# A vision tower with a mixture of experts on one core: what the turns of TensorE wait for, and attention slots written out instead of looped

## The chip, the core and the metric

The kernel runs on one core of a Trainium2 chip. The metric is the device time of one execution in microseconds (us): before the change 2462.65 us, the median of three runs (2461.75 to 2462.87). A core has a matrix engine (TensorE, PE in the profile, with its weight loads as PEld), a vector engine (VectorE, DVE), a scalar engine (ScalarE, ACT), a general engine (GpSimd, POOL) and an engine that starts transfers (SyncE, SP). Each runs its own list of instructions in order; they meet only at semaphores.

## The reference, cut to what matters

```python
h = x.reshape(b, s, f) @ tokW + pe                   # 8 images, 1024 tokens of 128
h = concatenate([cls_tok, h])                        # 1025 rows
h = h + attention1(layernorm(h))                     # 8 heads of 16, softmax over 1025 keys, output projection
x1 = layernorm(h, ln1); x = h + attention2(x1)       # the same again, with other weights
x2 = layernorm(x, ln2)                               # 8200 rows
gate_v, gate_i = top_k(softmax(x2 @ wr), 2)          # 64 experts, two for each row, capacity 512
y = gelu(buf @ w1 + b1) @ w2 + b2                    # buf: each expert's rows, scattered by gate_i and rank
out = h' + sum of the two y of each row, times gate_v
```

Sixteen attentions (8 images, two layers each) come first, then 64 experts.

## The kernel before, in words

**Slots.** Each attention is one slot, numbered n = 0 to 15; k = n mod 4. A slot has 64 steps t (head h = t // 8, chunk of keys c = t % 8). In every step PE issues two matmuls of maxima for the head two further on (line 601, `maxima`; for the last two heads they belong to the next attention), two matmuls of scores (line 627, `scores`), and eight products of probabilities and values (line 637, `values`). DVE reduces the maxima of the step (line 1122), ACT takes the exponential of the scores (line 1050). The row maximum of a head goes by `turn_maxima` through PE (line 618), ACT (line 954) and an SP transfer back into the stacked queries.

**Turns.** Everything else that TensorE computes is a turn: a short piece that fills one PSUM bank and is read out by exactly one engine, DVE or ACT. There are 27 to 48 turns in a slot, placed at fixed steps by the tables `STEP` and `EARLY`: `tm*` and `tv*` (maxima and values of a head), `FINISH` (the end of the attention before), `EMBED` and `PREPARE` (embedding, transposed normed rows nt0, nt1, ntc, projections q0, k0, q1, k1, v0, v1, the class row's qc, ck, cc, vc, cq0, cq1, pt, co, cf of the next one), `ROUTE` (the router). PE raises `xfull` after each turn, and the engine that reads the bank raises `xfree`.

**Banks.** Scores and turns share three banks (`BANKS = 3`) as a ring in the order of `bank_order`: (t,0), (t,1), then the turns of step t, and so on. `held_by` names who had the bank three places back, and `bank_free` (line 577) waits for its reader: on `exp` for a score, on `xfree` for a turn. `turn` (line 569) waits, ahead of that, until all earlier turns have been read. Maxima have four banks of their own, 3 to 6, the last of which, `psM`, `warm` also writes.

**Prologue.** Ahead of slot 0 the first attention is prepared with `z = Outside(-1)`: the 17 turns e0, e1, nt0, q0, k0, nt1, q1, k1, ntc, qc, ck, cc, vc, v0, v1, cq0, cq1 one after another with nothing between them but `warm`, matmuls on constants (after e1 forty, after q0, k0, q1, k1 and qc four each, after most of the others one or two). When k1 has been read, SP starts to stack queries and keys (`stack(0)`, `stack(1)`: 14 transfers each), and the first maxima wait for stack 0. Sixteen steps of maxima (two heads) follow, with tm0, pt, co and cf among them, and then slot 0. There `bank_free` waits for all 21 turns of the prologue.

**Loop.** `slots` (line 387) is called by all five engines. Slots 0 and 1 are written out, slots 2 to 13 are a hardware loop of three rounds with four slots in each, slots 14 and 15 are written out. Inside the loop each wait on a count that grows with n compares with a register. The loop jumps back after slot 5 and after slot 9.

After slot 15 come a tail with its own semaphores (the last router) and the experts, whose loops stay as they are.

Of the kernel before, what the change touches and what calls it, by code (L numbers as in the profile page):

```python
# [7 lines left out]
ALU = mybir.AluOpType  # L8
# [145 lines left out]

class Slot:


    def __init__(self, pair, k, prev=True, nxt=True, done=False):
# [6 lines left out]
        if prev:  # L165
            self.base = before * pair + (sum(len(c) for c in CYCLE[:k]) + len(PROLOGUE) + len(FIRST) - len(CYCLE[0]))
        else:
            self.base = len(PROLOGUE)

# [23 lines left out]
class Outside(Slot):  # L193


    def __init__(self, n):
        self.n, self.start = n, n < 0
        self.names = PROLOGUE if n < 0 else TAIL
        self.base = 0 if n < 0 else Slot(B // 2 - 1, 3).base + len(LAST)
        self.pair, self.k = (0, -1) if n < 0 else (B // 2, 0)  # L200
        self.prev, self.nxt = n >= 0, n < 0
# [5 lines left out]
def build(nc, x, cls_tok, pe, tokW, wq1, wk1, wv1, bq1, bk1, bv1, wo1, bo1,  # L207
# [3 lines left out]
    with ctx:  # L211
# [141 lines left out]
        class Turn:  # L353
# [14 lines left out]
            xfull xfree stk0 stk1 stk2 stk3 mrow0 mrow1 p1 p1u mr p2 exp av avs pd pe ut  # L368
            st ln lnlink bothlink biased hi qclink ohr ohp bd cm ce cmk ctx x2 gd ge tok rlink consts ohs runlink oh scat sidx gated rden x2g pcs normg normn x2f res resd0 resd1
# [16 lines left out]

        def slots(eng, slot):
# [3 lines left out]
            with eng.Fori(0, B // 2 - 1) as r:  # L391
# [22 lines left out]
        def _(sp):  # L414
# [27 lines left out]
            def stack(p, z=None):  # L442
# [3 lines left out]
                if z is not None:  # L446
                    sp.wait_ge(s["xfree"], z.turn("k1") + 1)
# [8 lines left out]
            def maxima_rows(z, h, name):  # L456

                sp.wait_ge(s["xfree"], z.turn(name) + 1)
# [44 lines left out]
            sp.wait_ge(s["xfree"], z.turn("k1") + 1)  # L503
# [63 lines left out]
        def _(pe_):  # L567

            def turn(z, name):

                v = z.turn(name)
                if later(v):
                    pe_.wait_ge(s["xfree"], v)
                if not isinstance(z, Outside):
                    bank_free(z, name)

            def bank_free(z, what):

# [69 lines left out]
            def prepare(z, name):  # L648
# [21 lines left out]
                elif name == "qc":  # L670
                    pe_.matmul(psX[:, 0:1], wq[:, a, :], nT[:, 0, 0:1], start=True, stop=True)
                    mm = pe_.matmul(psX[:, 1:2], wk[:, a, :], nT[:, 0, 0:1], start=True, stop=True)
                elif name in ("q0", "q1", "k0", "k1"):
                    i = int(name[1])
                    mm = pe_.matmul(psX[:, :], (wq if name[0] == "q" else wk)[:, a, :],
                                    nT[:, 1 + 4 * i:5 + 4 * i, :].rearrange("p c s -> p (c s)"),
                                    start=True, stop=True)
                elif name == "ck":
                    pe_.wait_ge(s["bd"], j + 1)
                    keys = bdp[:, 1, :, :].rearrange("p i h -> p (i h)").unsqueeze(1).broadcast_to(  # L680
# [15 lines left out]
                elif name in ("cq0", "cq1"):  # L696
                    i = int(name[2])
                    cs = slice(512 * i, 512 * i + 512)
                    pe_.matmul(x.heads, bdp[:, 0, 0, :], kh[:, cs], start=True, stop=False)
# [7 lines left out]
                elif name == "co":  # L707
                    for r in range(2):
# [3 lines left out]
                elif name == "cf":  # L712
                    pe_.wait_ge(s["cmk"], j + 1)
# [4 lines left out]
            def finish(z, name):  # L718
# [13 lines left out]
                elif name in ("o0", "o1"):  # L732
                    for c in range(4):
# [4 lines left out]
            def route(z, name):  # L738
# [88 lines left out]
            pe_.wait_ge(s["xfree"], z.base)  # L827
# [112 lines left out]
        def _(act):  # L940
# [9 lines left out]
            def turn_maxima(z, n, h, name):  # L950
# [3 lines left out]
                act.activation(mT[:, h % 2, :], Turn(z, name).m, ACT.Copy).then_inc(s["xfree"], 1)  # L954
# [5 lines left out]
            def prepare(z, name):  # L960
# [18 lines left out]
                if name in ("nt0", "nt1", "ntc"):  # L979
# [10 lines left out]
                    ins.then_inc(s["xfree"], 1)  # L990
# [9 lines left out]
                elif name in ("v0", "v1"):  # L1000
                    i = int(name[1])
                    act.activation(vt[:, w, 4 * i:4 * i + 4, :, 0:C], x4.rearrange("p c (h e) -> p c h e", h=H),
                                   ACT.Copy).then_inc(s["xfree"], 1)
                elif name == "vc":
                    act.activation(vcb[:, w, :], psX[:, 0:D], ACT.Copy).then_inc(s["xfree"], 1)
                elif name in ("cq0", "cq1"):
                    i = int(name[2])
                    act.activation(pc[:, 512 * i:512 * i + 512], x.heads, ACT.Copy).then_inc(s["xfree"], 1)
                elif name == "cf":
                    act.activation(clc[:, w:w + 1], x.col, ACT.Identity,  # L1010
                                   bias=bv[:, 0:1] if a == 0 else 0.0).then_inc(s["xfree"], 1)

            def finish(z, name):
# [3 lines left out]
                               bias=bv[:, 0:1] if (z.k - 1) % 4 // 2 == 0 else 0.0).then_inc(s["xfree"], 1)  # L1017

            def route(z, name):
# [14 lines left out]
                act.activation(dst, src, ACT.Copy).then_inc(s["xfree"], 1)  # L1034
# [73 lines left out]
        def _(dve):  # L1108
# [26 lines left out]
            def split_values(z, n, w, h, name):  # L1135
# [5 lines left out]
                                  Ut[:, :, h, :].rearrange("p (j i) e -> p j i e", i=2), ALU.add).then_inc(s["xfree"], 1)  # L1141

            def weigh(z, name):
                dve.wait_ge(s["xfree"], z.turn(name) + 1)
# [17 lines left out]
            def prepare(z, name, link):  # L1162
                j = z.n + 1
                a, w = (z.k + 1) % 4 // 2, (z.k + 1) % 2
                if name.startswith("stat1"):
                    part = "abc".index(name[5])
                    if part == 0:
                        dve.wait_ge(s["xfree"], z.turn("e1") + 1)
                    statistics(hb[:, w], 0 if z.start else 2 * z.n + 1, part)
                    return  # L1170
                if name == "cmaxa":

                    dve.wait_ge(s["xfree"], z.turn("cq0") + 1)
                    dve.tensor_reduce(csc[:, 1:2], pc[:, 0:512], AX_X, ALU.max)
                    return
                if name == "cmaxb":
                    dve.wait_ge(s["xfree"], z.turn("cq1") + 1)
# [8 lines left out]
                if name in ("e0", "e1"):  # L1186
                    i = int(name[1])
                    if i == 0:
                        if later(z.pair) or z.k == 3:
# [4 lines left out]
                                      ALU.add).then_inc(s["xfree"], 1)  # L1194
                elif name == "qc":
                    dve.tensor_scalar(qkc[:, 0:1], psX[:, 0:1], bq[:, 0:1] if a == 0 else 0.0, None, ALU.add)
                    ins = dve.tensor_scalar(qkc[:, 1:2], psX[:, 1:2], bk[:, 0:1] if a == 0 else 0.0, None, ALU.add)
                    ins.then_inc(s["xfree"], 1)
                    dve.wait_ge(s["xfree"], z.turn(name) + 1)
# [5 lines left out]
                elif name in ("q0", "q1", "k0", "k1"):  # L1205
# [6 lines left out]
                                             hi[:, cs].bitcast(F32), ALU.add, ALU.subtract).then_inc(s["xfree"], 1)  # L1212
                elif name == "ck":
                    dve.tensor_reduce(mxu[:, w, :, :, 1], psX.rearrange(
                        "p (c r i h) -> p r h c i", c=NC, i=2, h=H)[:, 0], AX_X, ALU.add).then_inc(s["xfree"], 1)
                elif name == "cc":
                    dve.tensor_copy(csc[:, 0:1], x.heads[:, 0:1]).then_inc(s["xfree"], 1)
# [644 lines left out]
```

## Time and profile before

| | |
|---|---|
| median of three runs | 2462.65 us |
| the profiled execution | 2467.48 us |
| its span, first to last instruction | 2465.8 us |
| slot 0 begins | at 80.2 us |
| slots 0 to 15 | 80.2 to 1883.8 us |
| tail | to about 1940 us |
| experts and output | to 2465.8 us |

Times of rows are microseconds from the start of the span. An idle time in square brackets is that of the engine just before the instruction, with what ended it; "issue" is a wait that nothing in the profile explains. One instruction comes once at the end of every slot: ACT's copy of the class row's result (line 1010, turn cf, step 63). The distance between two such rows is the length of the slot between them, so it serves as a ruler.

### The profile page before, as it was taken

To read this page: it belongs to the slowest core of one execution; us is meant where nothing else is said; L and a number is where in the kernel's file an instruction comes from. 1 tells how busy PE (TensorE), PEld (TensorE's weight loads), DVE (VectorE), ACT (ScalarE), POOL (GpSimd) and SP (SyncE) were. 2 spreads that over 40 slices of the span, in tenths; PEclk is the share of its full clock that TensorE was granted. 3 is DMA by queue.
4 is the path that set the end of the run, shared out by engine and by line. 5 is a ranking of instruction groups with operands and counts; after the bars stand their busy time and mean duration, and the time that the engine had idled before them with its cause. 6 is when DMAs were issued, how large, how long until landed. Compare 5 with 4: busy or idle time off the path is not lost. (4 is left out here: it accounts for less than half of the span.)

```text
span 2465.8 us, 57908 instructions
## 1 busy us (share of the span) xinstructions
PE 2274.0 (92%) x18187; PEld 1270.3 (52%) x18187; DVE 1904.5 (77%) x3605; ACT 1573.9 (64%) x3213; POOL 826.8 (34%) x1142
## 2 busy tenths in 40 slices
PE   7999999999999999999999999999998599999992
PEld 3444444444443444444444444444444499999992
DVE  3888888898887888888788898988895355666565
ACT  2577777777777777777777777778775144344440
POOL 2133121243422041534020334421024355556552
PEclk8799999999999999999999999999999799999996
DMA  2253512222221212131212222221212144344446
GB/s 56 47 144 105 122 30 43 50 37 61 34 46 34 40 39 49 37 55 33 49 36 46 43 40 50 35 44 28 35 21 65 58 125 134 118 125 138 140 120 236
DMA packets 116543, 169.26 MB, mean 69 GB/s; under 512 B 32231, under 2 KB 68203, under 8 KB 116288
## 3 DMA queue, kind: packets, MB, share of 16 engines
q1 hardware_dynamic: 95488, 130.37, 24.0%
q0 software_dynamic: 20800, 35.67, 4.4%
q8 instruction: 139, 2.28, 0.4%
q14 instruction: 116, 0.95, 0.1%
HBM read 70.61 MB, written 60.04 MB: 53 GB/s over the span
## 5 line engine op out<-in xcount | busy, mean ns | idle before, releaser
L1122 DVE TENSOR_REDUCE mxu<-ps 128x1 f32<-128x1024 f32 x1024 | 1237.5, 1217 | 151.7 <-PE ps L601 141.7
L1050 ACT ACTIVATE pr<-ps 128x512 f32<-128x512 f32 x2048 | 1107.8, 594 | 315.8 <-PE ps L627 291.8
L627 PE MATMUL ps<-qst,kst 64*128 64x512 f32 x2048 | 785.5, 458 | 12.2 <-DVE kl L1211 6.4
L601 PE MATMUL ps<-kst,qst 64*128 64x512 f32 x2048 | 765.8, 453 | 31.3 <-DVE mxu L1122 22.6
L637 PE MATMUL psV<-pr,vt 128*32 128x256 f32 x8192 | 659.4, 394 | 0.0
L601 PEld LDWEIGHTS ps<-kst,qst 64*128 64x128 f32 x2048 | 311.9, 188 | 324.0 <-DVE mxu L1122 154.6
L627 PEld LDWEIGHTS ps<-qst,kst 64*128 64x128 f32 x2048 | 325.4, 186 | 45.5 <-ACT pr L1050 24.5
L637 PEld LDWEIGHTS psV<-pr,vt 128*32 128x32 f32 x8192 | 162.0, 108 | 344.8 <-issue 249.2
L1673 POOL TENSOR_TENSOR Ut<-vcb,Ut 128x128 f32<-128x128 f32 x128 | 53.1, 418 | 751.8 <-ACT Ut L948 751.5
L1790 POOL DMA_INDIRECT shares<-hb,oidx x256 | 257.1, 1004 | 83.5 <-issue 83.5
L919 PE MATMUL ps<-ctxT,pr 128*128 128x128 f32 x2048 | 240.7, 276 | 1.2 <-DMA ctxT<-in_w 1.0
L919 PEld LDWEIGHTS ps<-ctxT,pr 128*128 128x128 f32 x2048 | 235.3, 192 | 5.7 <-DMA ctxT<-in_w 3.1
L1103 ACT ACT_TABLE_LOAD x32 | 41.1, 1283 | 299.5 <-PE ps L911 299.5
L1516 DVE CAST kh<-ps 128x512 fp32r<-128x512 f32 x64 | 44.0, 687 | 200.9 <-PE ps L901 200.8
L1103 ACT ACTIVATE pr<-ps,b1t 128x512 f32<-128x512 f32 x256 | 157.2, 693 | 1.4 <-PE ps L911 0.3
L909 PE MATMUL ps<-kh,qh 128*128 128x512 f32 x256 | 116.3, 454 | 5.6 <-DVE ql L1522 4.3
L910 PE MATMUL ps<-kh,ql 128*128 128x512 f32 x256 | 102.7, 401 | 0.0
L911 PE MATMUL ps<-kl,qh 128*128 128x512 f32 x256 | 102.5, 400 | 0.0
L909 PEld LDWEIGHTS ps<-kh,qh 128*128 128x128 f32 x256 | 79.5, 311 | 15.8 <-ACT pr L1103 15.2
L966 ACT ACTIVATE N<-hb,sm 128x128 f32<-128x128 f32 x144 | 67.0, 489 | 28.4 <-POOL sm L1612 21.1
L910 PEld LDWEIGHTS ps<-kh,ql 128*128 128x128 f32 x256 | 80.9, 316 | 0.3
L911 PEld LDWEIGHTS ps<-kl,qh 128*128 128x128 f32 x256 | 79.8, 312 | 0.4
(330 smaller groups left out, 2586.5 us busy)
## 6 DMA issues: line engine op xcount, KB each, us to landing
slots_in<-zero POOLq DMA_DIRECT2D x64, 264.0 KB, 3.6
N<-slots_in SPq DMA_DIRECT2D x64, 264.0 KB
qst<-qh SPq DMA_DIRECT2D x256, 64.0 KB
kst<-kh SPq DMA_DIRECT2D x256, 64.0 KB
nT<-in_w SPq DMA_DIRECT2D x64, 256.0 KB, 2.9
ctxT<-in_w SPq DMA_DIRECT2D x64, 256.0 KB
shares<-zero POOLq DMA_DIRECT2D x36, 256.0 KB
qst<-ql SPq DMA_DIRECT2D x128, 64.0 KB
```

The lines of the kernel that those rows point to most:

```text
L601: pe_.matmul(ps[:, BANKS + 2 * (t % 2) + i, :], qst[half, p, c * P:(c + 1) * P], kst[half, p, 512 * i:512 * i + 512], start=True, stop=Tru ...
L627: pe_.matmul(ps[:, z.bank((t, i)), :], kst[half, p, c * P:(c + 1) * P], qst[half, p, 512 * i:512 * i + 512], start=True, stop=True).then_i ...
L637: mm = pe_.matmul(psV[32 * j:32 * j + 32, 0:256], vt[:, w, c, h, :], pr[:, t % 4, 256 * j:256 * j + 256], start=(c == 0), stop=(c == NC - 1))
L909: pe_.matmul(ps[:, f, :], w1h[i][:, f:F:FC], xh[i], start=True, stop=False)
L910: pe_.matmul(ps[:, f, :], w1l[i][:, f:F:FC], xh[i], start=False, stop=False)
L911: pe_.matmul(ps[:, f, :], w1h[i][:, f:F:FC], xl[i], start=False, stop=True).then_inc(s["hp"], 1)
L919: mm = pe_.matmul(ps[:, 4 + i, c * P:(c + 1) * P], hid[i][:, f, c * P:(c + 1) * P], w2t[i][:, f, :], start=(f == 0), stop=(f == FC - 1))
L966: act.activation(N[:, c, :], hb[:, w, c, :], ACT.Identity, bias=sm[:, 3, c:c + 1], scale=sm[:, 4, c:c + 1]).then_inc(s["normn"], 1)
L1050: act.activation(pr[:, t % 4, 512 * i:512 * i + 512], ps[:, z.bank((t, i)), :], ACT.Exp, scale=SCALE).then_inc(s["exp"], 1)
L1103: act.activation(hid[i][:, f, :], ps[:, f, :], ACT.Gelu_apprx_tanh, bias=b1t[:, f, bass.ds(e, 1)]).then_inc(s["gl"], 1)
L1122: dve.tensor_reduce(mxu[:, w, h, c, 0:1], ps[:, first:first + 2, :].rearrange("p b s -> p (b s)"), AX_X, ALU.max).then_inc(s["p1u"], 1)
L1790: pool.indirect_dma_start(out=shares, out_offset=bass.IndirectOffsetOnAxis(ap=oidx[:, i, c:c + 1], axis=0), in_=yout[i][:, c, :], in_offse ...
```

## The change

`xfree` is split into two counts, `xact` raised by ACT and `xdve` raised by DVE, each after the same instructions as before. `freed(eng, z, name)` waits for the count that belongs to the reader of turn `name`. Every wait on `xfree` that stood for one turn becomes such a wait (in SP, DVE, POOL and PE); the semaphore `cmk` goes, with the instruction of DVE that raised it. A turn inside a slot no longer waits for all earlier turns: it waits for the former holder of its bank (as before) and, where it multiplies what a turn's reader wrote, for that reader. A turn of the prologue waits for the turn three places back and for such operands. `slots` writes all sixteen slots out.

```diff
+READ_BY_VECTOR = EMBED + ("q0", "k0", "q1", "k1", "qc", "ck", "cc", "pt", "co", "oc", "o0", "o1")
+
+def reader(name):
+    return "xdve" if name.startswith("tv") or name in READ_BY_VECTOR else "xact"
+
+def read_by(names):
+    return {r: sum(reader(n) == r for n in names) for r in ("xact", "xdve")}
...
+    def freed(self, name):
+        r = reader(name)
+        here = [n for n in self.names if reader(n) == r]
+        return r, self.read[r] + here.index(name) + 1
...
+        def freed(eng, z, name):
+            r, count = z.freed(name)
+            eng.wait_ge(s[r], count)
...
-            with eng.Fori(0, B // 2 - 1) as r:
+            for r in range(B // 2 - 1):
...
             def turn(z, name):
-                v = z.turn(name)
-                if later(v):
-                    pe_.wait_ge(s["xfree"], v)
                 if not isinstance(z, Outside):
                     bank_free(z, name)
+                elif z.names.index(name) >= BANKS:
+                    freed(pe_, z, z.names[z.names.index(name) - BANKS])
...
                 if before is None:
-                    pe_.wait_ge(s["xfree"], len(PROLOGUE))
+                    for r, count in read_by(PROLOGUE).items():
+                        pe_.wait_ge(s[r], count)
                 elif held in before.names:
-                    pe_.wait_ge(s["xfree"], before.turn(held) + 1)
+                    freed(pe_, before, held)
...
                 elif name == "qc":
+                    freed(pe_, z, "ntc")
...
+                    if name[0] == "q":
+                        freed(pe_, z, "nt%d" % i)
...
                 elif name == "ck":
                     pe_.wait_ge(s["bd"], j + 1)
+                    freed(pe_, z, "q1")
...
                 elif name in ("cq0", "cq1"):
...
+                    freed(pe_, z, "k%d" % i)
...
                 elif name == "co":
+                    freed(pe_, z, "pt")
+                    freed(pe_, z, "v1")
...
                 elif name == "cf":
-                    pe_.wait_ge(s["cmk"], j + 1)
+                    freed(pe_, z, "co")
...
                 elif name in ("o0", "o1"):
+                    freed(pe_, z, "ct%d" % int(name[1]))
...
                 elif name == "lga":
+                    freed(pe_, z, "xb")
...
                 elif name == "lgb":
+                    freed(pe_, z, "xc")
...
-            pe_.wait_ge(s["xfree"], z.base)
+            for r, count in z.read.items():
+                pe_.wait_ge(s[r], count)
...
-                    dve.tensor_tensor(cm[:, :], psX[:, 0:D], headmaskT[:, :], ALU.mult).then_inc(s["xfree"], 1)
-                    dve.sem_inc(s["cmk"], 1)
+                    dve.tensor_tensor(cm[:, :], psX[:, 0:D], headmaskT[:, :], ALU.mult).then_inc(s["xdve"], 1)
...
-            def ranks(b, turn):
-                pool.wait_ge(s["xfree"], turn + 1)
+            def ranks(b, z):
+                freed(pool, z, "posb")
```

## Rows read from the trace of the kernel before

**Rows 1.** The page: span, busy time and share, a queue, a transfer to its landing
```profile
span 2465.8 us, 57908 instructions
PE 2274.0 (92%) x18187; PEld 1270.3 (52%) x18187; DVE 1904.5 (77%) x3605; ACT 1573.9 (64%) x3213; POOL 826.8 (34%) x1142
...
q8 instruction: 139, 2.28, 0.4%
...
nT<-in_w SPq DMA_DIRECT2D x64, 256.0 KB, 2.9
```

**Rows 2.** The page's groups: count, busy us, mean ns, idle before
```profile
L1122 DVE TENSOR_REDUCE mxu<-ps 128x1 f32<-128x1024 f32 x1024 | 1237.5, 1217 | 151.7 <-PE ps L601 141.7
```

**Rows 3.** Stretches: length, busy us (count) by engine, TensorE clock, DMA share, GB/s
```profile
1682.00:1788.60 106.60, 104.03 (x903) 46.29 (x903) 91.77 (x143) 84.15 (x179) 13.54 (x24) 1.00 0.18 31
...
644.10:650.50 6.40, 6.40 (x37) 2.14 (x37) 4.07 (x6) 3.59 (x8) 4.88 (x6) 0.50 0.10 32
...
758.00:760.40 2.40, 2.40 (x14) 0.94 (x16) 1.30 (x2) 1.08 (x2) 0.00 (x0) 0.50 0.05 14
...
43.00:53.20 10.20, 9.58 (x40) 7.84 (x41) 0.44 (x2) 0.87 (x2) 0.00 (x0) 0.50 0.54 89
```

**Rows 4.** Timeline (start, duration), ACT's last instruction of a slot: the ruler
```profile
294.67 0.17 ACT L1010 ACTIVATE clc<-ps 128x1 f32<-128x1 f32 x1 [0.33 <-PE ps L715]
...
401.81 0.17 ACT L1010 ACTIVATE clc<-ps 128x1 f32<-128x1 f32 x1 [0.26 <-PE ps L715]
...
643.61 0.26 ACT L1010 ACTIVATE clc<-ps,bv 128x1 f32<-128x1 f32 x1 [0.26 <-PE ps L715]
...
754.04 0.17 ACT L1010 ACTIVATE clc<-ps 128x1 f32<-128x1 f32 x1 [0.26 <-PE ps L715]
...
867.48 0.17 ACT L1010 ACTIVATE clc<-ps 128x1 f32<-128x1 f32 x1 [0.26 <-PE ps L715]
...
1219.80 0.17 ACT L1010 ACTIVATE clc<-ps 128x1 f32<-128x1 f32 x1 [0.26 <-PE ps L715]
...
1332.60 0.17 ACT L1010 ACTIVATE clc<-ps 128x1 f32<-128x1 f32 x1 [0.26 <-PE ps L715]
...
1574.36 0.26 ACT L1010 ACTIVATE clc<-ps,bv 128x1 f32<-128x1 f32 x1 [0.26 <-PE ps L715]
...
1682.13 0.17 ACT L1010 ACTIVATE clc<-ps 128x1 f32<-128x1 f32 x1 [0.25 <-PE ps L715]
...
1788.75 0.17 ACT L1010 ACTIVATE clc<-ps 128x1 f32<-128x1 f32 x1 [0.34 <-PE ps L715]
```

**Rows 5.** Timeline behind slot 5, where the loop jumps back
```profile
757.63 0.17 DVE L1127 TENSOR_REDUCE mr<-mxu 128x8 fp32r<-128x16 f32 x1 [3.34 <-issue]
...
757.79 0.78 PE L601 MATMUL ps<-kst,qst 64*128 64x512 f32 x1 [3.79 <-issue]
```

**Rows 6.** Waits between 187.8 and 1883.8 us: total us, times, longest us
```profile
PEld ps L675 <- DVE ql L1211: 11.8, 12, 1.1
```

**Rows 7.** Waits between 20 and 84 us, the prologue
```profile
PE ps L675 <- DVE ql L1211: 1.6, 2, 0.8
...
PE ps L669 <- DVE kl L1211: 1.0, 1, 1.0
...
PE ps L666 <- DVE kl L1211: 0.8, 1, 0.8
```

**Rows 8.** Timeline of the prologue: k0, the read of k1, stack 0, maxima, scores
```profile
30.59 1.12 PE L675 MATMUL ps<-nT,wk 128*128 128x512 f32 x2 [0.81 <-DVE ql L1211]
...
39.40 0.75 DVE L1211 SCALAR_TENSOR_TENSOR kl<-ps,bk,kh 128x512 fp32r<-128x512 f32 x1 [2.01 <-ACT kh L998]
...
48.56 0.59 SPq L453 DMA_DIRECT2D kst<-kl  x1
...
58.24 1.20 DVE L1122 TENSOR_REDUCE mxu<-ps 128x1 f32<-128x1024 f32 x1
...
80.23 0.76 PE L627 MATMUL ps<-qst,kst 64*128 64x512 f32 x1
```

More of the change, by code:

```diff
@@ L168, in __init__ @@
             self.base = len(PROLOGUE)
+        self.read = read_by(PROLOGUE)
+        if prev:
+            done = read_by(FIRST + [n for c in CYCLE[1:k if k else 4] for n in c])
+            loops = read_by([n for c in CYCLE for n in c])
+            rounds = pair if k else pair - 1
+            self.read = {r: self.read[r] + done[r] + loops[r] * rounds for r in self.read}
+    def freed(self, name):
+        r = reader(name)
+        here = [n for n in self.names if reader(n) == r]
+        return r, self.read[r] + here.index(name) + 1
     def turn(self, name):
@@ L200, in __init__ @@
         self.pair, self.k = (0, -1) if n < 0 else (B // 2, 0)
+        last = Slot(B // 2 - 1, 3).read
+        self.read = {r: 0 if n < 0 else last[r] + read_by(LAST)[r] for r in last}
         self.prev, self.nxt = n >= 0, n < 0
@@ L446, in stack @@
                 if z is not None:
-                    sp.wait_ge(s["xfree"], z.turn("k1") + 1)
+                    freed(sp, z, "k1")
                 for h in heads_of(p):
@@ L456, in maxima_rows @@
             def maxima_rows(z, h, name):
-                sp.wait_ge(s["xfree"], z.turn(name) + 1)
+                freed(sp, z, name)
                 p0 = HALF * half_of(h) + GRP
@@ L502, in _ @@
             z = Outside(-1)
-            sp.wait_ge(s["xfree"], z.turn("k1") + 1)
+            freed(sp, z, "k1")
             stack(0)
@@ L953, in turn_maxima @@
                     act.wait_ge(s["mrow%d" % (h % 2)], 16 * (n * (H // 2) + h // 2))
-                act.activation(mT[:, h % 2, :], Turn(z, name).m, ACT.Copy).then_inc(s["xfree"], 1)
+                act.activation(mT[:, h % 2, :], Turn(z, name).m, ACT.Copy).then_inc(s["xact"], 1)
             def take_values(n, h):
@@ L1140, in split_values @@
                 dve.tensor_tensor(Ux[:, :, :].rearrange("p (j i) e -> p j i e", i=2), v4[:, :, :, 0:C + 1],
-                                  Ut[:, :, h, :].rearrange("p (j i) e -> p j i e", i=2), ALU.add).then_inc(s["xfree"], 1)
+                                  Ut[:, :, h, :].rearrange("p (j i) e -> p j i e", i=2), ALU.add).then_inc(s["xdve"], 1)
             def weigh(z, name):
-                dve.wait_ge(s["xfree"], z.turn(name) + 1)
+                freed(dve, z, name)
                 dve.reciprocal(rden[:, :], Ux[:, :, C]).then_inc(s["rden"], 1)
@@ L1176, in prepare @@
                 if name == "cmaxb":
-                    dve.wait_ge(s["xfree"], z.turn("cq1") + 1)
+                    freed(dve, z, "cq1")
                     link(dve.tensor_reduce(csc[:, 8:9], pc[:, 512:S], AX_X, ALU.max))
@@ L1197, in prepare @@
                     ins = dve.tensor_scalar(qkc[:, 1:2], psX[:, 1:2], bk[:, 0:1] if a == 0 else 0.0, None, ALU.add)
-                    ins.then_inc(s["xfree"], 1)
-                    dve.wait_ge(s["xfree"], z.turn(name) + 1)
+                    ins.then_inc(s["xdve"], 1)
+                    freed(dve, z, name)
                     dve.tensor_scalar(bd[:, 0, :], headmask[:, :], qkc[:, 0:1], None, ALU.mult)
@@ L1254, in route @@
                 if name == "rmaxa":
[L1256 removed]
+                    freed(dve, z, "lgb")
                     dve.tensor_copy(vtick[:, :], ones_f[:, :])
@@ L1762, in pool_slot @@
                         running(2 * z.pair if z.k == 3 else 2 * z.pair - 1)
-                        ranks(2 * z.pair if z.k == 3 else 2 * z.pair - 1, z.turn("posb"))
+                        ranks(2 * z.pair if z.k == 3 else 2 * z.pair - 1, z)
                 if z.prev and z.done and z.k == 1:
```

37 lines of the change are left out of this document (18 added, 19 removed).

## The prediction, made before the changed kernel ran

> **What bounds the kernel now.** I read the page first, then the groups, then one slot as a stretch, then the ruler of line 1010. The page gives a span of 2465.8 us with PE busy 92% of it and DVE 77% [rows 1], but the share of PE is a modelled one. In slot 14, a written-out slot, PE is busy 104.03 of 106.60 us, DVE 91.77 and ACT 84.15, and TensorE's granted clock is 1.00 all through [rows 3]. The reader is to see that two engines are nearly full. A step costs DVE one reduction of 1.217 us [rows 2], so 64 of them are 78 us; what is left is the extra reads of turns, statistics and the router. So a slot is paced by DVE and PE together, step by step, and a wait of TensorE matters only where it comes last.
>
> The question for each wait that goes is therefore: is it the last one at its place? I took that from the code's order of banks and then looked into the waits.
>
> **Edit 1, turns inside the slots: 0 us, bounds -6 and +2.** In every one of the six orders that `bank_order` makes, no step has two turns, and between two turns stand at least the two scores of a step. So a turn is at least three places behind the turn before it. If it is exactly three, its bank's former holder is that very turn, and `bank_free` waits for the same read as the wait that goes. If it is more, some score or turn in between took over the bank of the earlier turn and PE, in order, has already waited for its read. The wait on all earlier turns thus never comes last in a slot. The clearest row: k0 and k1 wait for DVE's read of q0 and q1, 11.8 us in twelve waits over the slots [rows 6]. A k is one to three steps behind its q, and where it is one, k takes q's bank and the wait must stay. The same reasoning covers the waits of SP, DVE and POOL on a single turn: they waited for that turn with all earlier turns read already. The new waits on operands (q for nt, o for ct, lg for xb and xc) name reads that are several places back, so they are fulfilled when PE arrives. Each is queued ahead of the next step's maxima on PE, which DVE would miss if it were late; I see nothing that makes it late. What can be gained is a word or two of PE's sequencer per turn. If half of the waits of [rows 6] went, the gain would be 6 us; a sequencer word more for the operand waits might cost 2. I take 0, as the ring's order decides.
>
> **Edit 2, the jumps back: -12.0 us, bounds -10 and -12.** The ruler [rows 4] gives slot 2, which is entered without a jump, 401.81 - 294.67 = 107.14 us. Slot 6 has the same k and comes behind a jump: 867.48 - 754.04 = 113.44. Slot 10 likewise: 1332.60 - 1219.80 = 112.80. That is 6.30 + 5.66 = 11.96 us for two jumps. The timeline shows what they are made of: PE stands 3.79 us and DVE 3.34 us for "issue" behind slot 5 [rows 5], and then TensorE works at 0.50 of its clock, the lower level of 1.2 GHz, after it had stood still (the stretch from 758.00) [rows 3]. Both go when nothing jumps. The lower end of the gain leaves 1 us a jump for steps that then meet other limits. No other work hides the jump: the two engines that pace a slot both stand in it.
>
> Here two pages of the Trainium skill speak, and they pull apart. Its "Advanced Engine Details and Errata", section "Control Flow Timing", gives a compare-and-branch about 108 ns; by that figure two jumps would be worth 0.2 us and the sum below would be 11.8 us smaller. The row with 3.79 us speaks against taking that for the whole cost. Its "Runtime: NRT & Kernel Launch", section "Instruction fetch mechanics", says that instructions are fetched ahead in sequence only and that a taken branch outside the fetched window stalls for its target; by that rule the 12 us go in full, and the row agrees.
>
> **Edit 3, constants for registers: -6.2 us, bounds -3 and -8.** Slots 2 and 14 have the same turns (k = 2). Slot 2 works with registers and takes 107.14 us, slot 14 is written out and takes 1788.75 - 1682.13 = 106.62 [rows 4]: 0.52 us less. Twelve slots come out of the loop: 12 x 0.52 = 6.2. The two heavier kinds (k = 3 and 0, six of the twelve) have no written-out twin with the same turns; they have more turns, but DVE has longer steps in them that cover PE's sequencer. If those six gained nothing the sum would be 3.1; at 0.8 a slot they give 8.
>
> **Edit 4, the prologue: -8.5 us, bounds -3.5 and -10.** Here turns stand next to each other, so the wait on all earlier ones is real. k0's matmul stood 0.81 us for the read of q0 [rows 8]; over both k it is 1.6 us, nt1 stood 0.8 us for the read of k0, and ntc 1.0 us for the read of k1 [rows 7]. With banks three places back free, each can follow the four warm matmuls at once; q1 and qc still wait for nt1 and ntc, their operands. So k1 runs 1.6 + 0.8 = 2.4 us earlier, and about 0.4 more as e1 need not wait for e0's read: 2.8 us at k1. ntc follows another 1.0 us earlier: 3.8 at qc.
>
> Then ck to cq1. In the stretch 43.00 to 53.20 TensorE is at 0.50 of its clock while busy 9.58 of 10.20 us [rows 3]; before it, PE had been standing for reads. With those standstills shorter I expect the higher level there; the work then takes about half, 5 us less. Together 8.8 us, so cq1 no longer gates. What is late next is stack 0: SP starts it when k1 is read, today 39.40 + 0.75 = 40.15 us, then 37.35. Its last transfer is issued at 48.56 + 0.59 = 49.15 [rows 8], 9.0 us behind the start. A transfer of another kind takes 2.9 us to its landing [rows 1]; I take that for this one. So stack 0 is there at 37.35 + 9.0 + 2.9 = 49.25, the first pair of maxima some 0.5 us later, and DVE's first reduction is at about 49.7 instead of 58.24 [rows 8]: 8.5 us. From there on the sixteen steps of maxima are DVE's own pace (58.24 to 80.23 is 22 us for 16 x 1.217 and small reads), so the slot start at 80.23 moves by the same 8.5. SP's queue behind stack 0 (stack 1, class rows, stack 2, the row of tm0) moves by 2.8 us only; the row of tm0 would be issued some 3 us sooner, still ahead of slot 0. If the clock stays at the lower level, qc's 3.8 us less a little is all that arrives: 3.5. If the landing is quicker than 2.9 us, 10.
>
> **Edit 5, the rest: 0.** The semaphore of cf, the tail's pair of waits and the POOL wait are single words beside waits that stay.
>
> **The sum.** -12.0 - 6.2 - 8.5 = -26.7 us. The profiled execution took 2467.48 us, 1.7 of it outside its span, so it would become 2440.8. It was 4.8 us above the median of the runs; I subtract from the median: 2462.65 - 26.7 = 2435.95, say 2436.
>
> **What the sum leaves out.** TensorE also falls to the lower level at the start of some slots without a jump, where a heavy slot ends. At slot 5 this is the stretch 644.10 to 650.50 [rows 3]; that slot takes 754.04 - 643.61 = 110.43 us against 107.77 of slot 13 (1682.13 - 1574.36), its like [rows 4]. That is 2.7 us. Six such places exist; whether each falls depends on where the slot lies in time, which moves. This can add or remove some 4 us.
>
> **Rivals.**
> A. The prologue stays at the lower clock, or SP's or ACT's order eats the overlap. For it: the stretch from 43.00 begins low, and ntc and qc are small work. Against it: the standstills get shorter. It gives 3.5 for 8.5 us: 2441.
> B. The old wait does come last inside slots, because reads by two engines finish in another order than the ring assumes. For it: 11.8 us of k on q, and its like at other turns. Against it: the ring makes them the same wait. At two to three times the 11.8 us over all kinds of turns it gives 26 to 35 us more: about 2405.
> C. Slower: longer code starves the engines. Place: instruction fetch of PE, the longest list. Price: if every one of the 15 boundaries between slots cost what a jump does, 6.0 us, that is 90 us against the 26.7 saved, so 2526; it decides from five such stalls, 30 us, on. For it: the largest instruction queue moves 2.28 MB in 139 packets [rows 1], so code comes from outside all the time. Against it: 57908 instructions in 2.28 MB mean that loop rounds are fetched anew today, and slot 14, fetched straight on, is the quicker twin.
> D. The change doesn't do what it says: registers stay in the waits or the jump remains. Then only the prologue counts: 2454. Nothing speaks for it.
>
> **How the numbers follow.** My forecast has a chance of 0.62, with its own range 2428 to 2444 (the bounds of edits 2 to 4 and the clock). A has 0.25, B 0.04, C 0.04, D 0.05. The range 2425 to 2449 holds the forecast's case and A with their clock falls. B, C and D and the far ends are left out, less than 2 in 10. 0.2% is 4.9 us, about what a measurement of this kernel can tell from no change. Faster by more than that: forecast, A, B and D, 0.94. Within: 0.03, a few fetch stalls that eat the gain. Slower: 0.03.
>
> **What would show it.** Right: no wait for "issue" of over 3 us behind slots 5 and 9; slots 6 and 10 as long as slot 2; slots of k = 1 and 2 at 106.6 to 106.8; slot 0 starting at about 72; k still waiting for q at 11 to 12 us over the slots. Wrong: a start of slot 0 at 77 (A), shorter steps at turns all through the slots (B), gaps for "issue" at boundaries or in the middle of slots (C).

## The result and the profile after

| | before | after |
|---|---|---|
| median | 2462.49 us (2461.75 to 2462.87, four runs) | 2443.51 us (2441.89 to 2448.78, four runs) |
| profiled execution, span | 2467.48, 2465.8 us | 2441.89, 2440.1 us |
| slot 0 begins | 80.2 us | 71.0 us |

A fourth run of the kernel before moves its median from 2462.65 to 2462.49 us. After to before is 0.992 with a 95% interval of 0.9908 to 0.9933. The changed kernel is 19.0 us faster by the medians; between the two profiled executions it is 25.6 us.

The page of the changed kernel, the lines that answer to [rows 1] and [rows 2]:

```profile
span 2440.1 us, 50853 instructions
PE 2259.0 (93%) x18187; PEld 1261.1 (52%) x18187; DVE 1908.9 (78%) x3605; ACT 1570.6 (64%) x3213; POOL 826.6 (34%) x1142
...
q8 instruction: 123, 2.02, 0.3%
...
L1165 DVE TENSOR_REDUCE mxu<-ps 128x1 f32<-128x1024 f32 x1024 | 1235.8, 1216 | 135.0 <-PE ps L633 130.0
```

The work is the same (PE x18187, DVE x3605). 7055 instructions are gone, all of kinds that the profile doesn't count as work (of registers, branches and semaphores). The queue of code carries 2.02 MB where it carried 2.28 MB.

The timeline of the changed kernel, the ruler that answers to [rows 4] (it is line 1053 now); the ends of slots 1, 2, 4, 5, 6, 11 and 12:

```profile
284.76 0.17 ACT L1053 ACTIVATE clc<-ps 128x1 f32<-128x1 f32 x1 [0.33 <-PE ps L754]
391.32 0.17 ACT L1053 ACTIVATE clc<-ps 128x1 f32<-128x1 f32 x1 [0.34 <-PE ps L754]
...
633.84 0.26 ACT L1053 ACTIVATE clc<-ps,bv 128x1 f32<-128x1 f32 x1 [0.34 <-PE ps L754]
740.70 0.17 ACT L1053 ACTIVATE clc<-ps 128x1 f32<-128x1 f32 x1 [0.33 <-PE ps L754]
847.25 0.17 ACT L1053 ACTIVATE clc<-ps 128x1 f32<-128x1 f32 x1 [0.34 <-PE ps L754]
...
1425.62 0.26 ACT L1053 ACTIVATE clc<-ps,bv 128x1 f32<-128x1 f32 x1 [0.33 <-PE ps L754]
1549.14 0.26 ACT L1053 ACTIVATE clc<-ps,bv 128x1 f32<-128x1 f32 x1 [0.34 <-PE ps L754]
```

Slot 2 takes 391.32 - 284.76 = 106.56 us (107.14 before), and slot 6 takes 847.25 - 740.70 = 106.55 where it took 113.44. The jump is gone. But slot 12 takes 1549.14 - 1425.62 = 123.52 us, and a slot of its kind takes 120.9 when nothing disturbs it. (Below, slots with k = 1 and 2 are called light, those with k = 3 and 0 heavy. Where no ruler is named, the length of a slot goes from its first score matmul to that of the next slot; away from the jumps it differs from the ruler's by at most 0.6 us.)

Stretches of the changed kernel (columns as in [rows 3]): slots 5, 6 and 14, then the last 10.4 us of slot 11 and the first 6.8 us of slot 12:

```profile
634.10:740.60 106.50, 104.09 (x904) 46.12 (x904) 92.15 (x143) 84.00 (x178) 32.31 (x45) 1.00 0.25 43
740.60:847.10 106.50, 104.09 (x903) 46.27 (x902) 91.74 (x143) 84.17 (x179) 15.18 (x27) 1.00 0.23 40
1655.90:1762.50 106.60, 104.18 (x905) 46.33 (x904) 91.82 (x143) 84.16 (x179) 13.55 (x24) 1.00 0.19 32
...
1415.00:1425.40 10.40, 7.92 (x81) 3.39 (x79) 10.00 (x35) 5.53 (x11) 1.06 (x4) 1.00 0.47 80
1425.40:1432.20 6.80, 6.57 (x39) 2.35 (x38) 4.59 (x7) 3.80 (x9) 5.28 (x6) 0.51 0.09 29
```

Slots 5 and 6, which lay before and behind a jump, are now like slot 14, which was written out before too. The last two rows show that the clock falls where no jump is left. Over the end of slot 11 PE works 7.92 of 10.40 us while DVE is full (10.00), since the heavy slot's last steps give DVE more to read; then the granted clock is 0.51, the lower level, for the first 6.8 us of slot 12. The same kind of stretch doesn't always bring a fall: at the end of slot 3 PE works 8.03 of 10.50 us in this profile, and the clock stays at 1.00.

The prologue's timeline in the changed kernel, which answers to [rows 8]: k0, the read of k1, stack 0, the first pair of maxima, DVE's first reduction, the first score of slot 0:

```profile
28.88 1.02 PE L710 MATMUL ps<-nT,wk 128*128 128x512 f32 x2
...
35.63 0.75 DVE L1254 SCALAR_TENSOR_TENSOR kl<-ps,bk,kh 128x512 fp32r<-128x512 f32 x1 [0.97 <-ACT kh L1041]
...
45.48 0.59 SPq L485 DMA_DIRECT2D kst<-kl  x1
...
48.20 1.16 PE L633 MATMUL ps<-kst,qst 64*128 64x512 f32 x4 [0.97 <-DMA kst<-kl]
...
48.93 1.23 DVE L1165 TENSOR_REDUCE mxu<-ps 128x1 f32<-128x1024 f32 x1 [0.28 <-PE ps L633]
...
70.97 0.76 PE L659 MATMUL ps<-qst,kst 64*128 64x512 f32 x1
```

k0 no longer stands for the read of q0. k1 is read 3.77 us earlier (39.40 to 35.63), and the first maxima now wait for a transfer, `kst<-kl`. DVE's first reduction is at 48.93 instead of 58.24, and slot 0 starts 9.26 us earlier.

The waits of the changed kernel between 178 and 1859 us, which answer to [rows 6]:

```profile
PEld ps L710 <- DVE ql L1254: 10.5, 12, 0.9
```

k still waits for q in twelve places, for 10.5 us where it was 11.8.

### The profile page after: what moved, and what is told of

Same layout as the page of the kernel before. It is cut to its first block, busy times and chain, and to the rows that moved or that the text cites. A ratio compares the mean times of both kernels' runs of the same rounds, so it can differ in the third digit from the quotient of the medians.

```text
span 2440.1 us, 50853 instructions
## 1 busy us (share of the span) xinstructions
PE 2259.0 (93%) x18187; PEld 1261.1 (52%) x18187; DVE 1908.9 (78%) x3605; ACT 1570.6 (64%) x3213; POOL 826.6 (34%) x1142
## 3 DMA queue, kind: packets, MB, share of 16 engines
q8 instruction: 123, 2.02, 0.3%
## 4 chain that ended last, share of the span: by engine, by line
PE 60%; DVE 22%; POOL 6%; issue 5%; ACT 3%; DMA 2%; SPq 1%; DVEq 0%; POOLq 0%; ACTq 0%
PE ps L633 17%; PE psV L669 15%; DVE mxu L1165 10%; PE ps L962 8%; PE ps L710 3%; PE ps L659 2%; PE ps L952 2%; DVE st L1201 2%; PE ps L953 1%; PE ps L954 1%; PE ps L774 1%; POOL slots_in L1746 1%; PE ps L944 1%; PE ps L677 1%; DVE kl L1254 1%
## 5 line engine op out<-in xcount | busy, mean ns | idle before, releaser
L659 PE MATMUL ps<-qst,kst 64*128 64x512 f32 x2048 | 775.8, 454 | 13.7 <-DVE kl L1254 7.6
L1715 POOL TENSOR_TENSOR Ut<-vcb,Ut 128x128 f32<-128x128 f32 x128 | 53.2, 418 | 732.7 <-ACT Ut L991 732.4
```

The source lines that it names most:

```text
L659: pe_.matmul(ps[:, z.bank((t, i)), :], kst[half, p, c * P:(c + 1) * P], qst[half, p, 512 * i:512 * i + 512], start=True, stop=True).then_i ...
```

## The experiments

All times below are medians; "before" is the kernel before, run on the same chip in the same series.

**Which half brings what: two kernels, each with one half.** `unroll_only` keeps the old waits and writes the slots out.

```diff
-            with eng.Fori(0, B // 2 - 1) as r:
+            for r in range(B // 2 - 1):
```

> The kernel before with all slots written out, and nothing else. Theory: two jumps (12 us) and register counts (about 5 us in twelve slots) go, the prologue stays. From a median of 2462.5 that is 2445.5, plus up to 8 us if TensorE's clock falls at heavy stretches of slots as it did in the profile after. Slot 0 starts at 80.2 us as before, slots 6 and 10 take 106.6 us, no wait for issue of over 3 us behind slots 5 and 9. Rival (the turns' waits count inside slots too): this kernel is then over 12 us slower than the whole change, 2456 or more, as the prologue alone explains 9.

`turns_only` has the new waits and keeps the loop.

```diff
-            for r in range(B // 2 - 1):
+            with eng.Fori(0, B // 2 - 1) as r:
```

> The whole change with the loop put back: turns wait by bank and operands, slots 2 to 13 loop. Theory: only the prologue gains, 9.2 us: 2453.3. Slot 0 starts at 71.0 us, slots 1 to 14 are as long as before (107.14 for slot 2, 121.2 for slot 3), both jumps are there with 3.8 us for issue each. Rival (turn waits come last inside slots): slots of 39 turns get shorter by 1 us or more each, and the time falls below 2440.

Before: 2465.05. `unroll_only` took 2451.41 (2449.26 to 2454.28), ratio 0.9946 (0.9932 to 0.9959): 13.6 us. `turns_only` took 2454.70 (2448.41 to 2456.11), ratio 0.9951 (0.9937 to 0.9965). Both halves gain. But their gains add up to 24.0 us, and the whole change gives 19.0. Stretches of `unroll_only`, slot 2 and slot 7:

```profile
294.20:400.90 106.70, 104.16 (x905) 46.38 (x905) 91.87 (x143) 84.17 (x179) 15.16 (x27) 1.00 0.24 42
...
857.80:978.90 121.10, 111.83 (x965) 52.15 (x965) 106.47 (x206) 87.21 (x188) 35.19 (x54) 1.00 0.23 42
```

In `turns_only` slot 2 takes 106.9 us, so the half microsecond of a light slot belongs to the loop's registers, as in edit 3. (In the profiles of the four kernels with the loop slot 2 takes 106.9 to 107.1 us, in those without it 106.4 to 106.6, `serial_in_slots` below excepted; a single later slot can stray by 0.4, as slot 6 of `unroll_only` does with 107.0.) But a heavy slot takes 121.10 here, 121.15 to 121.21 in the kernel before, and 120.9 in `turns_only` and in the changed kernel: in the six heavy slots constants bring 0.1 us, not 0.5, and the new waits 0.2. And PE stands less at the two jumps of `turns_only` than in [rows 5]. They are, on PE's timeline:

```profile
747.09 0.79 PE L633 MATMUL ps<-kst,qst 64*128 64x512 f32 x1 [2.37 <-issue]
...
1209.63 0.78 PE L633 MATMUL ps<-kst,qst 64*128 64x512 f32 x1 [3.03 <-issue]
```

**Jump or registers.** `one_round_loops` was to keep registers and have no jump back that is taken:

```diff
-            with eng.Fori(0, B // 2 - 1) as r:
+            for first in range(B // 2 - 1):
+                with eng.Fori(first, first + 1) as r:
```

> The kernel before with the loop of three rounds made three loops of one round each: counts still come from registers, but nothing jumps back to code fetched long ago. Theory (the cost of a jump is its target, which has to be fetched, and the clock that falls meanwhile): 12 us go and the register counts stay, 2450.5; slots 6 and 10 at 107.1 us. Rival (the gap belongs to the loop's bookkeeping, its registers set up anew in each round): the gaps of 3.8 us stay, 2462.5.

It took 2450.81 (2449.56 to 2453.64), ratio 0.9946 (0.9933 to 0.996), and executed 51038 instructions where `unroll_only` executed 50994 and the kernel before 57908. The stretch of slot 6 is 106.60 us, as long as with constants:

```profile
748.50:855.10 106.60, 104.03 (x903) 46.28 (x902) 91.73 (x143) 84.16 (x179) 15.16 (x27) 1.00 0.23 40
```

So few instructions mean that a loop of one round came out with constants: the registers went with the jump, and the run is a second `unroll_only`. It doesn't tell the two apart: inconclusive.

**Is the wait on all earlier turns redundant in a slot (edit 1 against rival B).** `serial_in_slots` is the changed kernel with that wait put back, by both counts:

```diff
                 if not isinstance(z, Outside):
+                    here = z.names[:z.names.index(name)]
+                    for r, count in read_by(here).items():
+                        pe_.wait_ge(s[r], z.read[r] + count)
                     bank_free(z, name)
```

> The whole change, but each turn in a slot again waits, ahead of its bank, until all earlier turns of its slot have been read. Theory (in the ring of three banks that wait never comes last): the same as the whole change, 2443.5 with slots of k = 1 and 2 at 106.5 to 106.6 us; at most 0.1 us a slot for a second word in TensorE's sequencer. Rival (turns do overlap now): slots get longer by 0.5 us or more each, over 8 us in all.

It took 2449.80 (2444.59 to 2451.84), ratio 0.9931 (0.9918 to 0.9945). The stretches of slot 2, of slot 7, of 3.4 us inside slot 7, and of slot 12:

```profile
285.90:392.80 106.90, 104.00 (x905) 46.32 (x904) 91.95 (x143) 84.15 (x179) 15.01 (x27) 1.00 0.23 42
...
853.30:975.60 122.30, 113.23 (x966) 52.56 (x966) 106.76 (x206) 87.13 (x188) 35.19 (x54) 0.99 0.21 42
911.10:914.50 3.40, 3.40 (x14) 1.15 (x14) 1.66 (x3) 1.62 (x4) 0.00 (x0) 0.50 0.19 70
1435.90:1557.00 121.10, 111.55 (x965) 51.85 (x966) 107.20 (x206) 86.84 (x187) 52.12 (x72) 1.00 0.24 44
```

Slot 7 is 1.4 us longer than in the changed kernel, but it holds a fall of the clock; slot 12, a heavy one without a fall, takes 121.1, 0.2 more than the changed kernel's. The light slots have no fall, and they take 106.9 to 107.2 where the changed kernel takes 106.5 to 106.7: 0.4 to 0.5, where at most 0.1 was expected. Taken alone this looks like a small rival B. But `unroll_only` waits for the same reads, by one count, and its light slots without a fall take 106.5 to 106.7 (slot 6 alone 107.0) and its heavy ones 121.1. So in the light slots no read is late that the ring doesn't wait for; what differs from the changed kernel is the number of waits, two more ahead of each of 27 to 48 turns. There the wait is redundant, and a redundant wait isn't free on PE. Two cost more than twice what one does; that stays unexplained. For the 0.2 us of a heavy slot, which both kernels with that wait lose, no run tells its price from a late read.

**How far the changed kernel scatters.** The changed kernel itself, twice more, in later series:

> The whole change once more, five rounds. The single parts gave 2451.41 (slots written out) and 2454.70 (turns) against 2465.05 for the kernel before. Theory (each run of each kernel loses 4 to 9 us at places where TensorE's clock falls in heavy slots, and the parts add up, 13.6 + 10.4): about 2441, scattered over 5 us or more. Rival (the parts overlap, so that the whole is worth 19 us as in the first four runs): 2446.

> The whole change a third time, on the same chip as the three above, to have its scatter and its falls once more. Theory: median 2443 to 2447, scattered over 5 us, its clock at half for 7 to 17 us in all between 90 and 1860 us, at steps 31 of heavy slots or at the start of the slot behind one. Rival (nine runs so far were unlucky): 2440 or less.

2446.86 (2444.34 to 2450.78) against 2465.70 before, ratio 0.9924 (0.991 to 0.9937); and 2445.06 (2444.67 to 2445.51), ratio 0.9922 (0.9909 to 0.9936). The second was expected at 2441 if the gains of the two halves add up, and at 2446 if they overlap; it came out at the latter, and where the halves' 5 us overlap isn't shown. The gain is the same each time, but the times are 1.5 to 3.4 us above the first, and the profiles show the falls of the clock in other slots each time. A scatter of over 5 us within the last was expected; it was 0.8.

**What the falls of the clock cost.** `hold_after` is the changed kernel in which PE repeats maxima, at some steps of the heavy slots, into the same bank with the same result, so that PE has more to do there:

```diff
-            def maxima(n, h, c, i):
+            def maxima(n, h, c, i, extra=0):
...
+                for _ in range(extra):
+                    pe_.matmul(ps[:, BANKS + 2 * (t % 2) + i, :], qst[half, p, c * P:(c + 1) * P],
+                               kst[half, p, 512 * i:512 * i + 512], start=True, stop=True)
...
+                        extra = 1 if z.prev and z.nxt and z.k in (3, 0) and (24 <= t < 34 or t >= 57) else 0
```

`hold_before` is the kernel before with the same edit.

> The whole change with TensorE kept busier where heavy slots (k = 3 and 0) leave it idle: in steps 24 to 33 and from 57 on each maxima matmul is issued twice into the same bank, 0.43 us more work in steps of 2 to 3 us; the output is unchanged. Theory (falls of the clock at steps 31 and 0 to 2 of heavy slots and after them cost 4 to 9 us a run, and cause the scatter): no half-clock stretch between 90 and 1840 us, light slots 106.5, heavy slots 120.9 to 121.3, a span of 2433 to 2436, and runs that scatter by 2 us or less. Rival (the scatter is elsewhere, as in the experts): the same median and scatter as the whole change, or slower by the extra matmuls, 0.1 to 0.4 us a step in 17 steps of 6 slots, 10 us or more.

> The kernel before with the same doubled maxima. Theory: its runs lose less at heavy slots too, 4 to 6 us, 2460, with the falls behind the two jumps left, as those follow 3.8 us of standing. Then the whole change is worth the same 26 to 27 us between two kernels whose clock is held. Rival (falls come only with the change): 2465 as before.

`hold_after` took 2437.93 (2436.86 to 2438.5), ratio 0.9883 (0.9868 to 0.9898): 8.9 us faster than the changed kernel in the same series and 5.6 below its first median, by doing more work. Its stretches: slot 11, the last 10.6 us of it, and the start of slot 12:

```profile
1303.60:1424.60 121.00, 117.42 (x999) 57.28 (x998) 105.72 (x206) 87.58 (x188) 35.14 (x54) 1.00 0.22 42
...
1414.00:1424.60 10.60, 10.04 (x92) 5.04 (x90) 10.20 (x36) 5.72 (x12) 1.18 (x3) 1.00 0.47 77
1424.60:1431.40 6.80, 6.80 (x59) 2.98 (x59) 6.49 (x10) 5.40 (x14) 5.23 (x6) 1.00 0.16 41
```

and its ruler about slot 12:

```profile
1424.41 0.26 ACT L1057 ACTIVATE clc<-ps,bv 128x1 f32<-128x1 f32 x1 [0.40 <-PE ps L757]
...
1545.43 0.26 ACT L1057 ACTIVATE clc<-ps,bv 128x1 f32<-128x1 f32 x1 [0.40 <-PE ps L757]
```

PE is now busy 10.04 of 10.60 us at the end of slot 11, the clock stays at 1.00, and slot 12 takes 121.02 us instead of 123.52. The 34 extra matmuls of a heavy slot (17 steps of two) cost it some 0.1 us. The falls are the cause of the long heavy slots.

`hold_before` took 2464.85 (2461.72 to 2468.58), ratio 0.9997 (0.9988 to 1.0006). Some 5 us less than before were expected, and it gained nothing: each heavy slot became about 1.1 us longer there (122.3 in the profile, against 121.2), some 7 us in six, and that ate what the held clock gave. Why extra matmuls cost ten times more beside register counts isn't shown. What it gives is a second measure of the jump. Its ruler about slot 6:

```profile
752.27 0.17 ACT L1014 ACTIVATE clc<-ps 128x1 f32<-128x1 f32 x1 [0.26 <-PE ps L718]
...
863.91 0.17 ACT L1014 ACTIVATE clc<-ps 128x1 f32<-128x1 f32 x1 [0.26 <-PE ps L718]
```

That is 111.64 us for slot 6 where slot 2 takes 107.14: 4.50 us for the jump, not 6.30, and slot 10 gives 4.45. PE stood 2.67 us at the first:

```profile
754.90 0.69 PE L604 MATMUL ps<-kst,qst 64*128 64x512 f32 x1 [2.67 <-issue]
```

**The halves again, with the clock held.** `hold_unroll_only` and `hold_turns_only` are `unroll_only` and `turns_only` with the same extra maxima.

> The kernel before with all slots written out and the doubled maxima in heavy slots. Beside the whole change with doubled maxima (2437.93) it differs by the turns alone, with no falls of the clock in the slots of either. Theory (turns are worth 6.5 to 9.2 us in the prologue, by where the clock falls there, and 1 to 2 us in the slots): 2446 to 2448. Rival (the turns' part is smaller than the profiles say, and the 8 us that are missing between the medians lie there): 2441 or less.

> The whole change with the loop put back and the doubled maxima. Beside 2437.93 it differs by the loop alone. Theory: two jumps at 4.6 to 6.0 us each (by how long the clock stays at half behind them), 3 to 4 us for register counts, and some 6 us for doubled maxima, which cost 1.1 us a heavy slot where counts come from registers: 2455 to 2459. Rival (a jump costs less in most runs than in the profiles, 3 us): 2452 or less.

`hold_unroll_only` took 2447.82 (2445.83 to 2449.32), ratio 0.9933 (0.992 to 0.9945). Against `hold_after` the new waits bring 2447.82 - 2437.93 = 9.9 us; the two runs are of different series, whose kernels before took 2464.54 and 2465.70, so this is good to a microsecond or two. `hold_turns_only` took 2454.23 (2451.37 to 2455.47), ratio 0.9957 (0.9944 to 0.997), just under what was expected. That is 16.3 us above `hold_after`, but some 5.4 of it are the extra maxima's own cost beside registers (heavy slots of 121.9 against 120.95 in `turns_only`, six of them, less the 0.1 each that they cost `hold_after`). The loop is then worth some 11, less than the 13.6 of `unroll_only`. Its two jumps stood PE for

```profile
745.85 0.79 PE L636 MATMUL ps<-kst,qst 64*128 64x512 f32 x1 [2.47 <-issue]
...
1209.05 0.49 PE L636 MATMUL ps<-kst,qst 64*128 64x512 f32 x1 [2.66 <-issue]
```

**What gates the prologue now.** `fewer_warm` is the changed kernel with one matmul on constants instead of four after q0, k0 and q1.

```diff
-WARM = {... "q0": 4, "k0": 4, "q1": 4, ...}
+WARM = {... "q0": 1, "k0": 1, "q1": 1, ...}
```

> The whole change with one warm matmul instead of four behind q0, k0 and q1 in the prologue. Theory (k1's read starts stack 0, and stack 0 is what the first maxima wait for): k0, nt1 and k1 follow 0.65 us sooner each, the slots start at 69.1 instead of 71.0 us, 1.9 us gained. Rival (without the warm matmuls TensorE stands more and its clock falls before ck, or SP's order decides): slot 0 starts at 71 or later.

It took 2443.50 (2442.27 to 2446.8), ratio 0.9911 (0.9895 to 0.9926). Slot 0 starts at

```profile
69.22 0.76 PE L659 MATMUL ps<-qst,kst 64*128 64x512 f32 x1
```

instead of 70.97. With the old waits such matmuls filled time in which PE stood for a read anyway; now k1 comes behind them in order, SP starts stack 0 when k1 is read, and they delay both. By the medians the gain is not told apart from the scatter.

**A version that beats both.** `best` has the extra maxima, the fewer matmuls of the prologue, and six more matmuls without effect in step 55 of slot 15, in whose last steps the kernel issues such matmuls anyway (two in each step, three more now beside each) and where the clock fell too:

```diff
+                                fill(n, h, c, i, 3 if t == 55 else 0)
```

> The whole change with doubled maxima in heavy slots, one warm matmul instead of four behind q0, k0 and q1 in the prologue, and in slot 15 at step 55 three more fill matmuls for each of its two, to keep the clock there. Theory: slot 0 starts at 69.2 to 70 us (1.8 sooner or more), slot 15 takes 95.2 instead of 96.47 us: 2437.93 - 1.8 - 1.3 = 2434.8. Rival (fewer warm matmuls lower the clock in the prologue, and the fall in slot 15 is not caused by its wait at step 55): 2438.

It took 2434.93 (2434.44 to 2435.64), ratio 0.9882 (0.9867 to 0.9898), 10.1 us below the changed kernel in the same series. Its slot 15 stays at the full clock, and slot 0 starts at 69.26:

```profile
1754.50:1850.40 95.90, 93.56 (x868) 41.59 (x864) 78.31 (x150) 76.07 (x160) 25.95 (x37) 1.00 0.07 13
```

## Why the prediction was right, and where its steps missed

The forecast was 2436 with 2428 to 2444 as its own range; the measured median is 2443.51, at its upper edge and inside the range of 2425 to 2449. The direction and the two main causes held. The gain is 19.0 us, not 26.7.

**Edit 1, turns inside the slots (0 us): right in its reason, a little small.** k still waits for q, 10.5 us in twelve places (11 to 12 were predicted), and a light slot gained nothing from the new waits. A heavy slot gained 0.2 us (121.1 in `unroll_only`, 120.9 after), some 1.2 us in all. In the light slots `serial_in_slots` speaks for the price of the waits themselves, not of late reads; in the heavy ones that is open. Rival B fell with that: its 26 to 35 us are nowhere.

**Edit 2, the jumps (-12.0): the cause right, the size too large. This term was mis-sized.** No wait for "issue" of a jump is left, and slots 6 and 10 are as long as slot 2. But 6.0 us a jump was read from one execution, and in that one both jumps were dear: PE stood 3.79 us behind slot 5 [rows 5] and 3.81 behind slot 9, against 2.37 to 3.03 in the six profiled jumps of `turns_only`, `hold_turns_only` and `hold_before`. By the ruler those six cost 4.2 to 6.1 us each, 4.9 in the mean, and the two of one execution 9.0 to 10.9 together. `unroll_only` gives 13.6 us for edits 2 and 3 together, and with some 4 for edit 3 that leaves 9.6 for two jumps. The kernel before has only one profile, so its own jumps weren't measured twice.

The Trainium skill gives about 108 ns for a compare-and-branch ("Advanced Engine Details and Errata", "Control Flow Timing"), far below what PE stands here. The Trainium skill also names a stall for a taken branch outside the fetched window ("Runtime: NRT & Kernel Launch", "Instruction fetch mechanics"). The gaps of 2.4 to 3.8 us agree with that, but no run here shows the fetch itself.

**Edit 3, constants (-6.2): half right, the second term that was mis-sized.** Light slots gained 0.5 us (slot 2: 107.14 to 106.61 in `unroll_only`) to 0.7 (slot 13: 107.20 to 106.52), as predicted or a little more. The heavy ones gained 0.1, near the case that the prediction named as its lower bound: 3 x 0.53 + 3 x 0.68 + 6 x 0.1 makes some 4. That DVE comes last there and covers PE's sequencer, as the prediction says, would explain it; no run shows it.

**Edit 4, the prologue (-8.5): right in its gate, and near in its size, partly by luck.** k1 3.8 us earlier (predicted 2.8), the higher clock for part of ck to cq1, stack 0 as the new gate (0.97 us of waiting for `kst<-kl`), the first reduction at 48.93 (predicted 49.7), slot 0 at 70.97 (predicted about 72). Inside that sum three sizes were off and nearly cancelled: k1 was 1.0 us earlier than predicted, SP took 9.7 us to issue stack 0 where 9.0 was taken, and the first maxima ran 2.1 us behind the last issue where 2.9 was taken for the landing. And 80.2 us was the latest start of slot 0 among the five profiles with the old waits (78.0 to 80.2); with the new waits seven profiles have it at 70.5 to 72.4, which makes 7.9 us between the means. The clock is the part that was only half so:

```profile
39.50:43.50 4.00, 4.00 (x21) 3.54 (x21) 0.34 (x2) 0.57 (x2) 0.00 (x0) 0.57 0.51 84
43.50:49.90 6.40, 4.89 (x25) 2.37 (x23) 2.76 (x6) 3.29 (x6) 0.00 (x0) 1.00 0.50 83
```

These stretches of the changed kernel show it mostly at the lower level until about 43 us and at the full one behind that, where it had been low from 43.0 to 53.2 [rows 3]. In the two later profiles of the changed kernel it was low in the prologue's same part for 3.4 and 6.8 us. The rest of the gain holds since stack 0, not cq1, comes last. Rival A (slot 0 at 77) fell.

**The sum against the median: a choice that failed.** Against its own time the sum was near: 2467.48 - 26.7 = 2440.8, and the profiled execution after took 2441.89. But that one was the lowest of its four runs, 1.6 below their median, and the one before was 4.8 us above its own; the prediction took the whole 26.7 from the median. Part of the excess sat in the very term that goes: two jumps of 12.0 us where three other profiles show 9.0 to 10.9. What is only in one execution can't be saved from the median.

**"What the sum leaves out" (some 4 us either way): half of the places right, the weight too small.** The prediction looked for falls of the clock at starts of slots behind heavy ones. They are there, but others stand in the middle of heavy slots (in slot 3 of the changed kernel from 449.3 to 452.7 us, 58 us into it) and in slot 15. Falls of the clock cost the kernel before some 5.5 us in heavy slots and behind them (2.7 at slot 5, 1.4 each in slots 8 and 9 of its profile), besides those at the jumps. In the three profiles of the changed kernel they cost 7.9 to 8.7, slot 15 included. `hold_after` shows that those in slots 1 to 14 can be removed, and the median then falls by 5.6 to 8.9. So the change gave back 2 to 3 us there by the profiles. Why the falls cost more after is not shown.

Together: 13.6 for the loop by `unroll_only`; 7.4 to 8.7 for the prologue (slot 0 at 71.0 to 72.3 in three profiles after, at 79.7 in `unroll_only`); 1.2 for the slots; less 1 to 2 for the clock, as `unroll_only` had falls of its own worth 6.5. That makes 20 to 22.5, where 18.8 to 19.5 was measured in three series. With the clock held edits 1 and 4 gave 9.9, as the prologue and the slots would. Of the 7.7 us between the predicted gain and the measured one, 2.4 are edit 2, 2.2 edit 3, 1 to 2 the clock beyond what `unroll_only` holds already, and up to 1.1 the prologue; edit 1 gave 1.2 more than predicted; some 1 to 3 us stay unassigned. Rival C, starved fetch, fell: no "issue" gap of a jump's size stands at any boundary. Rival D fell with the gone jumps.

**What stays open.** Jump and registers have no run that separates them, only lengths of slots. The gains of the halves exceed that of the whole by 5 us, and no run says where. Slot 15, tail and experts together took between 675 and 680 us from profile to profile with the same code; that wasn't pursued.

## What to carry to other kernels

When a profiled execution lies above the median, look for which terms hold the excess before taking them from the median: here the two loop jumps cost 12.0 us in it and 9.0 to 10.9 in others. Look at what a loop's jump back stops: here it stopped both engines that set the pace, and TensorE's clock was lower behind it. Where a ring of buffers already orders the work and its pieces stand at least the ring's length apart, as the turns in the slots do, a wait for all earlier pieces is redundant, and where there is no ring, as in this prologue, it is real. After a wait goes, look for what was put beside it as filling, and where TensorE has idle time under another engine's load, see whether work without effect that holds its clock is cheaper than the falls.

## What the runs showed of the hardware that was not expected

- The jump back of this loop, in eight profiled cases of four kernels, costs between 2.4 and 3.8 us of standing on PE, and 4.2 to 6.3 us of a slot.
- TensorE's clock falls to the lower level not only where it stands, but behind a stretch in which it was busy 7.92 of 10.40 us; with 10.04 of 10.60 it stayed, and once it stayed with 8.03 of 10.50 as well. A fall cost 1.0 to 2.7 us of a slot where it could be read alone, and one of the kernel before, at the end of slot 3, nothing.
- Two more waits ahead of each turn, which the order of the banks makes redundant, cost 0.4 to 0.5 us in a slot of 106.5 and 0.2 in one of 120.9.
- 34 more matmuls in a heavy slot cost 0.1 us with constant counts and 1.0 to 1.1 with counts in registers.
